# A delta-rule turn in a new order on all engines: u0, K1 and half of V0 one turn ahead, output turned in its own bank

### What does this kernel compute?

```python
q = _causal_conv_silu(x @ Wq, conv_q_w).reshape(B, L, H, Dh)          # H = 8, Dh = 128
k = _causal_conv_silu(x @ Wk, conv_k_w).reshape(B, L, nh, H, Dh)      # nh = 2 keys per step
v = _causal_conv_silu(x @ Wv, conv_v_w).reshape(B, L, nh, H, Dh)
...
def step(state, inp):
    q_t, k_t, v_t, b_t, g_t = inp
    state = state * jnp.exp(g_t)[..., None, None]
    for j in range(nh):
        kj = k_t[:, j]
        corr = jnp.einsum('bhk,bhkv->bhv', kj, state)
        u = (v_t[:, j] - corr) * b_t[:, j][..., None]
        state = state + jnp.einsum('bhk,bhv->bhkv', kj, u)
    return (state, jnp.einsum('bhk,bhkv->bhv', q_t, state))
...
gate = (x @ Wg).reshape(B, L, H, Dh)
o = o * jax.lax.rsqrt(jnp.mean(o * o, axis=-1, keepdims=True) + EPS)
o = o * norm_w * jax.nn.silu(gate)
out = o.reshape(B, L, H * Dh) @ Wo
```

### What does the change do?

The four engines and the DMA queue of the delta turn get a new order. Projections of the next unit: K0 goes to the middle of the turn, K1 and the first half of V0 to its end, GB to the upper lev bank near its start. u0 is computed at the end of the turn before. The output is transposed into ob in place of chn, and the waits on it and on the gated queries stand before the first output product. The masks of the inverse become ScalarE copies with a scale of one column; the last one copies both operands at once with -1, and the sum subtracts. The sums of squares of the output come from ScalarE's accumulator. Tables are loaded two units ahead.

```diff
         s = sems
         UNITS = B * H
 
-        BANK = {K0: r[0], K1: r[1], V0: r[2], QB: r[3], V1: r[2], GB: r[3]}
-        TURN = {K0: 0, K1: 1, V0: 2, QB: 3, V1: 4, GB: 5}
+        gate_b = lev[:, 1].rearrange("p c n -> p (c n)")
+        BANK = {K0: r[0][:], K1: r[1][:], V0: r[2][:], QB: r[3][:], V1: r[2][:], GB: gate_b}
+        TURN = {K0: 0, K1: 1, V0: 2, QB: 3, V1: 4}
+        PROJ = {K0: 0, K1: 1, V0: 2, GB: 3, QB: 4, V1: 5}
...
-                sp.wait_ge(s["d_bv"], 2 * u + 2)
-                tables(u + 1, 1 - par)
...
+                sp.wait_ge(s["d_wlo"], u + 2)
+                weights(hp * QN + q + 2)
+                sp.wait_ge(s["d_bv"], 2 * u + 4)
+                tables(u + 2, par)
...
-                sp.wait_ge(s["d_wlo"], u + 2)
-                weights(hp * QN + q + 2)
...
-                        mm = M.matmul(lev[0:C, e, p, 0:C], T2[h, p, :], nu2[h, p, :], start=True, stop=True)
+                        mm = M.matmul(lev[0:C, e, p, 0:C], last[h, 0, p, :], last[h, 1, p, :], start=True, stop=True)
...
             def chain_u(u, par, c):
                 if c == 0:
-                    pe.wait_ge(s["d_oT"], u + 1)
                     pe.wait_ge(s["d_U"], NLV * u + 1)
...
             def chain_s(u, q, c, made, ready=None):
                 if c == 0:
                     pe.wait_ge(s["d_kend"], 2 * made - 1)
-                    pe.wait_ge(s["d_qg"], made)
                     pe.wait_ge(s["d_at"], made)
-                    pe.wait_ge(s["d_on"], u + 1)
                 pe.wait_ge(s["d_us"], NC * u + c + 1)
                 if c < NC - 1:
                     M.matmul(chn[:, 2, :], kend[(q + 2) % QN][:, c, :], us[:], start=True, stop=True).then_inc(s["d_ds"], 1)
                 dst = ob[:, c // 2, :]
+                if c == 0:
+                    pe.wait_ge(s["d_qg"], u + 1)
+                    pe.wait_ge(s["d_oT"], u + 1)
                 mm = M.matmul(dst, at[(q + 2) % QN][:, c, :], us[:], start=(c % 2 == 0), stop=False)
                 if ready is not None:
-                    have_mask(u, ready)
+                    ready()
                 if c:
...
-                if own:
-                    pe.wait_ge(s["d_qsq"], u + 1)
-                    project(u, par, K1)
-                chain_u(u, par, 0)
-                if own:
-                    pe.wait_ge(s["d_bv"], 2 * u + 1)
-                    project(u, par, V0, (0,))
+                if own or inverse:
+                    project(u, par, V0, (1,))
                 chain_s(u, q, 0, made)
                 if own:
-                    project(u, par, V0, (1,))
+                    project(u, par, GB, (0,))
...
-                chain_s(u, q, 4, made)
+                chain_u(u, par, 4)
                 if own:
                     read_out(1).then_inc(s["d_kq"], 1)
-                if inverse:
-                    have_inverse(u, own)
-                chain_ks(u, q, 5)
+                chain_s(u, q, 4, made, (lambda: have_inverse(u, own)) if inverse else None)
                 if inverse:
                     nu_small(u, o)
+                chain_ks(u, q, 5)
+                if own:
+                    pe.wait_ge(s["d_kend"], 2 * u + 4)
+                    pe.wait_ge(s["d_ksq"], 2 * u + 2)
+                    transposes(qtr_b, lambda m: qT[:, m * P:(m + 1) * P], TT, s["d_qtr"])
+                if inverse:
+                    have_mask(u, 0)
                 chain_u(u, par, 5)
-                if own:
-                    pe.wait_ge(s["d_gate"], u + 3)
-                    spread_end(u + 1)
-                chain_s(u, q, 5, made, 0 if inverse else None)
                 if inverse:
                     un_small(u)
+                chain_s(u, q, 5, made)
+                if own:
+                    pe.wait_ge(s["d_conv"], 5 * u + 6)
+                    spread_end(u + 1)
+                    spread_read(u + 1)
                 chain_ks(u, q, 6)
                 if own:
-                    pe.wait_ge(s["d_conv"], 5 * u + 6)
-                    spread_read(u + 1)
+                    if hp * QN + q == H - 1:
+                        pe.wait_ge(s["d_x"], 32 * b + 64)
+                    pe.wait_ge(s["d_wlo"], u + 2)
+                    pe.wait_ge(s["d_at"], u + 2)
+                    project(u + 1, 1 - par, K0, (0,))
                 if inverse:
                     have_U(u, 0)
                     have_copy(u, 0)
...
                     nu_mid(u, o)
                 chain_s(u, q, 6, made)
                 if own:
+                    project(u + 1, 1 - par, K0, (1,))
                     spread_start(u + 1)
...
                 if own:
                     pe.wait_ge(s["d_silu"], 5 * u + 7)
+                    pe.wait_ge(s["d_exp"], 3 * u + 5)
+                    transposes(vtr_b[0], lambda c: keys(vT)[:, c, :], HC, s["d_vtr"])
                     pe.wait_ge(s["d_exp"], 3 * u + 6)
-                    transposes(vtr_b[0], lambda c: keys(vT)[:, c, :], HC, s["d_vtr"])
-                chain_s(u, q, 7, made)
-                if own:
-                    transposes(vtr_b[1], lambda c: keys(vT)[:, HC + c, :], HC, s["d_vtr"], lambda: have_U(u, 1))
-                elif inverse:
-                    have_U(u, 1)
+                    transposes(vtr_b[1], lambda c: keys(vT)[:, HC + c, :], HC, s["d_vtr"])
+                chain_s(u, q, 7, made, (lambda: have_U(u, 1)) if inverse else None)
                 if inverse:
                     nu_last(u, o)
                 if own:
-                    pe.wait_ge(s["d_kend"], 2 * u + 4)
-                    pe.wait_ge(s["d_ksq"], 2 * u + 2)
-                    transposes(qtr_b, lambda m: qT[:, m * P:(m + 1) * P], TT, s["d_qtr"])
-                    if hp * QN + q == H - 1:
-                        pe.wait_ge(s["d_x"], 32 * b + 64)
-                    pe.wait_ge(s["d_wlo"], u + 2)
-                    pe.wait_ge(s["d_at"], u + 2)
-                    project(u + 1, 1 - par, K0, (0,))
+                    pe.wait_ge(s["d_qsq"], u + 2)
+                    project(u + 1, 1 - par, K1, (0,))
                 if inverse:
                     have_copy(u, 1)
-                    have_mask(u, 2)
-                if own:
-                    project(u + 1, 1 - par, K0, (1,))
+                if own:
+                    project(u + 1, 1 - par, K1, (1,))
                 if inverse:
                     un_last(u)
+                if own:
+                    pe.wait_ge(s["d_bv"], 2 * u + 3)
+                    project(u + 1, 1 - par, V0, (0,))
                 pe.wait_ge(s["d_on"], u + 2)
                 for m in range(TT):
-                    mm = M.transpose(chn[:, m, :], on[:, m, :], ident)
+                    mm = M.transpose(ob[:, m, :], on[:, m, :], ident)
                 mm.then_inc(s["d_ot"], 1)
+                if inverse:
+                    chain_u(u + 1, 1 - par, 0)
...
+            def mask_small(u):
+                act.wait_ge(s["d_nu"], NLV * u + 1)
+                A(parity(nu0)[:, :, :, SM:2 * SM], lev[:, :, :, 0:SM], ACT.Copy, scale=levels[:, 0, 0:1]).then_inc(s["d_nus"], 1)
+
+            def mask_mid(u):
+                act.wait_ge(s["d_nu"], NLV * u + 2)
+                A(parity(nu1), lev[:, :, :, 4 * SM:6 * SM], ACT.Copy, scale=levels[:, 1, 0:1]).then_inc(s["d_nus"], 1)
+
             def copy_small(u):
 
-                act.wait_ge(s["d_U0"], u + 1)
+                act.wait_ge(s["d_un"], NLV * u + 1)
                 for q in (0, 2):
                     ap = T[QUAD[q], :, QUAD[q].start:QUAD[q].start + SM]
                     dst = bass.AP(tensor=ap.tensor, offset=ap.offset, ap=[list(ap.ap[0]), [2 * P, HC], [P + (C if q == 0 else -C), 2], [1, SM]])
                     ins = A(dst, lev[QUAD[q], 0, :, 2 * SM:4 * SM].rearrange("p c (e n) -> p c e n", e=2), ACT.Copy)
                 ins.then_inc(s["d_Tc"], 1)
 
-            def copy_turned(u):
-                act.wait_ge(s["d_T"], u + 1)
-                A(T2[:], lev[:, 0, :, 0:C], ACT.Copy).then_inc(s["d_Tc"], 1)
+            def copy_last(u):
+
+                act.wait_ge(s["d_nu"], NLV * u + 3)
+                ap = lev[:, 0, :, 0:C]
+                both = bass.AP(tensor=ap.tensor, offset=ap.offset, ap=[list(ap.ap[0]), [HC * P + C, 2], [P, HC], [1, C]])
+                A(last[:], both, ACT.Copy, scale=-1.0).then_inc(s["d_Tc"], 1)
...
                 par = q % 2
                 copy_u(u, 0)
                 if own:
-                    first_tap(u, par, K1)
+                    A(tiny[:], tiny[:], ACT.Silu)
                     silu(u, q, K0)
                     first_tap(u, par, V0)
                 copy_u(u, 1)
                 if own:
+                    act.wait_ge(s["d_proj"], NB * u + 1 + PROJ[GB] + 1)
+                    act.wait_ge(s["d_oT"], u + 1)
+                    A(gate[q][:], gate_b, ACT.Silu).then_inc(s["d_gate"], 1)
                     silu(u, q, K1)
                     first_tap(u, par, QB)
...
                 if own:
+                    act.wait_ge(s["d_qg"], u + 2)
```

(191 more changed lines are left out.)

35 lines of the change are left out of this document (11 added, 24 removed).

### What did one profiled run look like?

The page is one execution under the profiler, slowest core; times in us unless marked ns, Lnnn a source line. Parts: engine busy times, 40 slices in busy tenths (PEclk is TensorE's granted clock), DMA queues, the critical chain, the costliest instruction groups (busy, mean ns, idle before and its releaser), DMA issues. The chain is left out here.

```text
span 4405.5 us, 108341 instructions
## 1 busy us (share of the span) xinstructions
PE 3908.8 (89%) x38383; PEld 3237.2 (73%) x38383; DVE 2930.5 (67%) x7506; ACT 2141.5 (49%) x5597; POOL 1579.3 (36%) x2836
## 2 busy tenths in 40 slices
PE   5688888888989988888998769979999999999979
PEld 5477777777777777777777668857777777777768
DVE  4577777777767777777777444456776776676655
ACT  3355555555555555555555234344444444444344
POOL 0466666666666666656666200000000000000000
PEclk9999999999999999999999689989999999999989
DMA  4333333233333333333332232121111111111021
GB/s 159 93 80 86 83 80 90 80 81 98 84 93 82 81 93 80 87 83 80 89 80 80 59 134 86 40 82 47 52 43 42 52 48 37 52 48 47 11 69 34
DMA packets 543102, 322.34 MB, mean 73 GB/s; under 512 B 251600, under 2 KB 500944, under 8 KB 540880
## 3 DMA queue, kind: packets, MB, share of 16 engines
q1 hardware_dynamic: 542544, 315.17, 24.8%
HBM read 230.98 MB, written 83.99 MB: 71 GB/s over the span
## 5 line engine op out<-in xcount | busy, mean ns | idle before, releaser
L972 DVE SCALAR_TENSOR_TENSOR g_conv<-g_r,g_taps,g_conv 128x511 f32<-128x511 f32 (+2 forms) x961 | 697.4, 741 | 90.3 <-ACT g_conv L851 80.3
L855 ACT ACTIVATE g_us<-g_chn 128x128 f32<-128x128 f32 x528 | 146.4, 277 | 741.2 <-PE g_chn L668 740.2
L2030 ACT ACTIVATE a_pr<-a_pr,a_low 128x128 f32<-128x128 f32 (+3 forms) x512 | 286.5, 560 | 394.1 <-DVE a_low L2175 378.1
L2330 POOL TENSOR_TENSOR a_dg<-a_const,a_fl 128x384 fp32r<-128x384 f32 x32 | 26.4, 826 | 1154.2 <-DVE a_fl L2182 1154.2
L560 PE MATMUL g_r<-g_x_hi,g_w_hi 128*128 128x512 f32 x770 | 364.8, 474 | 79.6 <-DVE g_nu L992 67.8
L2175 DVE CUSTOM_DVE_ANT_0 a_pr<-a_sc,a_bias 128x128 f32<-128x128 f32 (+3 forms) x512 | 242.0, 486 | 192.4 <-issue 174.0
L560 PE MATMUL g_r<-g_x_hi,g_w_lo 128*128 128x512 f32 x770 | 308.1, 400 | 0.0
L560 PE MATMUL g_r<-g_x_lo,g_w_hi 128*128 128x512 f32 x770 | 305.2, 396 | 0.0
L1858 PE MATMUL a_out<-a_pt,a_v 128*128 128x512 f32 (+3 forms) x1024 | 297.2, 433 | 0.9 <-DVE a_oT L2195 0.9
L668 PE MATMUL g_chn<-g_R,g_U 128*128 128x128 f32 x924 | 229.8, 334 | 72.1 <-DVE g_U L998 64.7
L1165 POOL TENSOR_TENSOR g_gsum<-g_tab,g_const 128x512 fp32r<-128x512 f32 x65 | 67.9, 1044 | 628.3 <-DMA g_tab<-tab_d 628.2
(11 more groups left out here) (367 smaller groups left out, 11674.7 us busy)
## 6 DMA issues: line engine op xcount, KB each, us to landing
g_w_raw<-w_heads SPq DMA_DIRECT2D x66, 768.0 KB, 4.7
lower_d<-g_L SPq DMA_DIRECT2D x64, 512.0 KB, 3.4
g_U<-upp_d SPq DMA_DIRECT2D x64, 512.0 KB, 5.7
a_w<-w_groups SPq DMA_DIRECT2D x32, 640.0 KB, 4.4
oT_d<-g_oT SPq DMA_DIRECT2D x67, 256.0 KB, 5.6
g_T<-low_d SPq DMA_DIRECT2D x64, 256.0 KB, 3.7
g_T<-low_d SPq DMA_DIRECT2D x128, 128.0 KB, 4.1
f_oT<-oT_d SPq DMA_DIRECT2D x8, 2048.0 KB, 9.4
```

The source lines that it names most:

```text
L972: ins = V.scalar_tensor_tensor(out=y[:, k:L], in0=x[:, 0:L - k], scalar=tap, in1=y[:, k:L], op0=ALU.mult, op1=ALU.add)
L2030: A(pr[g % 2][:, i, 0:width(i)], pr[g % 2][:, i, 0:width(i)], ACT.Exp, scale=-1.0, bias=low[g % 2][:, i:i + 1], accum_out=tot[g % 2][:, i: ...
```

### What were the times without the change?

| | |
|---|---|
| time, median of 3 | 4420.04 us (4418.19 to 4425.27) |
| profiled execution | 4407.28 us, span 4405.5 us |
| mean granted TensorE clock | 0.948 |
| busy TensorE, VectorE, ScalarE, GpSimd | 3908.8, 2930.5, 2141.5, 1579.3 us (89%, 67%, 49%, 36%) |

### Did it help?

New time over old: 0.968, so faster.

The changed kernel takes 4280.63 us (median of 4 runs, 4265.74 to 4295.05) against 4422.66 us for the kernel before on the same chip: a ratio of 0.968, 95% interval 0.9645 to 0.9714, or 142 us less. The forecast was 4240 us, 180 us less, with a range of 4140 to 4370. The profiled execution itself took 4295.05 us, with a span of 4293.2.

The account below looks back on a forecast made before the run. TensorE, running in order, was taken to bound each turn by its work plus 4.3 us of waits. Removing 3.3 us, less 0.5 of new waits, leaves 2.8; 64 turns give 180 us, so 4420 becomes 4240 us, range 4140 to 4370.

Parts of the forecast that it names:

- waits in TensorE's in-order stream: Delta stage: TensorE's work plus 4.3 us of waits on a serial chain of eight chunks bounds the 36.20 us turn.
- the early tables were put off the path: GpSimd: loading tables ahead lifts 628.2 us of waiting, off TensorE's path except through the decay factor; no term given.
- the gated queries: Turn's end: the first state product no longer waits for GpSimd's gated queries, removing 0.96 us a turn.
- the wait of u0: Turn's end: u0 need not wait for the output product, as the output turns in its own bank; 0.31 us a turn.
- The two terms for the inverse: TensorE's waits for the last mask and the small-level sum, 67.8 and 63.6 us over 64 turns, removable.
- The estimate of new waits: Delta turn: the new order brings 0.5 us of new waits a turn, leaving 2.8 us of gain.
- The four terms that were to go: TensorE's removable waits for output product, gated queries, last mask and small-level sum: 0.31 + 0.96 + 1.06 + 0.99 = 3.3 us a turn.
- The way to the other side: Mid-turn K0 waits for GpSimd's split weights and ScalarE's copies delay the chain: about 4465 us; chance of slower 0.11.
- The other half of that way: ScalarE's extra copies delay the chain, helping give back the 3.3 us a turn and 0.7 more; no separate size.

### Why was the prediction right, and which of its steps failed?

The forecast held in direction and range: 142 us less against 180. Its cause, waits in TensorE's in-order stream, shows in the trace: in the turns at the full clock the mean fell from 34.07 to 31.89 us while TensorE's busy time fell by 0.44 us only, and over all 62 turns that do not drain the pipeline waiting is 1.08 of the 1.71 us gained. Its account of what made that possible did not hold.

**The step that failed: the early tables were put off the path.** The prediction said that loading the tables two units ahead lifts GpSimd's 628.2 us of waiting, "off TensorE's path except through the decay factor", and gave it no term. That exception decided the outcome: the main cause of the 142 us is the new order together with a decay factor that comes in time for it. The new order puts the first half of the decayed Gram matrix on VectorE ahead of R4, the chain's step on VectorE for chunk 4, so the decay factor is needed earlier, and GpSimd makes it after sums that need the table. With the new order but the tables one unit ahead the kernel took 4401.68 us, 0.6% less than before; with the early tables (and the weight loads that move with them) but the old order, 4408.16 us, 0.4% less; with both, 3.2% less. Neither half carries the gain, and the two add up to 1.0%. In the old order a loss came with the early tables, a wait for VectorE's copy of the first state that grew from 24.0 to 79.2 us in the profiled execution, so the 0.4% may not be all that they saved there. That it is the decay factor, and not the transfer, was shown by leaving the table late and moving only GpSimd's sums behind the factor: 4304.25 us, 2.65% less than before. Which parts of the new order bring how much of the gain was not separated.

**Why a late factor costs so much.** With the tables late VectorE waited 116.0 us for the factor and TensorE 103.9 us for VectorE, up to 5.8 us at once. After one such stand of 5.33 us the granted clock was 0.50, with TensorE busy throughout, where it had been 1.00 ahead of it. Over the 62 turns the mean turn was 35.79 us with late tables and 34.21 with early ones, at a mean clock of 0.929 and 0.970; 1.18 of these 1.58 us is TensorE's busy time for the same work and only 0.40 its waiting. So about three quarters of the price falls on instructions that wait for nothing. By the Trainium skill, "TensorE: Matmul & The Clock Gate", Part 1, the low level is the default and activity releases the high one. The trace agrees, with 0.50 behind the stand and 1.00 ahead of it.

**Two terms of the sum were mis-sized.** The prediction took 0.96 us a turn for the gated queries, from one turn, and multiplied it by 64, which is 61 us. The waits of the whole stage had that at 15.4 us, in 17 turns, each of them ending within 0.3 us after the gated queries. For the wait of u0, the first product of the next unit's chain, on the output it took 0.31 us, 20 us in all; the stage had 15.3. Putting that wait back in the changed kernel brought 61.0 us of waiting and cost about 9 us by the middle of ratios whose intervals overlap (0.970 against 0.968), while the next wait in the stream shrank by 45 us. The two terms for the inverse held better: of 67.8 us for the last mask 35.9 remained, and the 63.6 us for the small-level sum went to nothing. Whether the projection K0 in the middle of the turn or the masks on ScalarE did that was not tried.

**The estimate of new waits was too small.** It was 0.5 us a turn, 32 us. Two terms alone came to 55: the wait for VectorE's copy of the first state grew by 32.0, from 24.0 to 56.0 us, and the one for the next row's activations, which K0 now needs earlier, is new with 23.1. The first was the larger loss. Ahead of that copy stands a 128x4 instruction on VectorE, the query denominator, that in the turn looked at lasted until GpSimd's current one was over: 891 ns in the median and 4769 at most. It was long before the change too, 524 ns in the median and 2418 at most. In these runs it was longer where GpSimd no longer stood for the tables: with late tables and the new order it took 450 ns and the copy's wait was 17.2 us, with early tables and the old order 1058 ns and 79.2 us. Moved, in the changed kernel, to where GpSimd was in instructions of 0.2 to 0.3 us, it took 164 ns, the copy's wait fell to 0.2 us, and the kernel took 4220.96 us, 4.7% less than before rather than 3.2%. That is 68 us by the middle of the ratios, more than the 38 us by which the gain fell short of the forecast. Requesting the activations earlier removed their wait and gave 4265.41 us, with an interval that overlaps the changed kernel's.

**That the number came so near is in part luck.** The four terms that were to go, 3.3 us a turn or 212 us in all, stand in the waits of the stage with 162 us before and 36 after. With the 55 us of the two waits that grew, 71 us are left, half of the measured 142. A part of the rest is TensorE's busy time, which fell by 0.63 us a turn over the 62 turns and for which the forecast had no term.

**The way to the other side** was that K0 waits for the split weights. In the changed kernel it is not among the waits; with GpSimd's sums moved it was 43.5 us, so the slack there is often under the 2.1 us that the sums take. The other half of that way, ScalarE's extra copies delaying the chain, was small: the state product's wait for ScalarE grew from 1.9 to 14.0 us.

### What carries over to other kernels?

When work on an in-order engine is moved ahead, ask for each operand that it brings forward who makes it, and what that engine makes first; an idle wait on a third engine, harmless in the old order, can take back most of what the new one gains. Size a wait from the sum over the stage and its count, not from one turn times the turns. A wait put back or taken away in an in-order stream is worth only what the next wait does not take over.

### What did the runs show of the hardware?

A VectorE instruction of 128x4 with both inputs in SBUF took from 152 to 4769 ns, and in the turn looked at ended within 0.01 us of GpSimd's (1091.03 and 1091.02); the profile counts this as busy time, and no row of waits names it. By the Trainium skill, "SBUF — State Buffer", Who interferes with whom, a VectorE instruction with two SBUF inputs contends with a GpSimd instruction that reads SBUF, and the one that comes second blocks until the first is done. The trace agrees: GpSimd's began at 1089.75 and VectorE's at 1089.98. In the kernel before the same step had one tensor input and took from 147 to 2418 ns; in one turn it ended at 1024.83 and GpSimd's at 1024.80.

With late tables, over a stand of TensorE of 5.33 us the granted clock averaged 0.76, and behind it was at the lower level, 0.50, up to 1294.00 in the windows view, 10 us of unbroken work. The changed kernel's turn from 1086.77, with waits of 0.58, 0.21, 0.15 and 0.55 us in the timeline, ran at 1.00 throughout.
